# A Mamba scan: skip term on GpSimd, step sizes as logarithms in the decays, the turned input copied by ScalarE

## The diff under test

The matmuls with a diagonal matrix of D, which added the skip term to y in PSUM, are left out. GpSimd instead multiplies the turned x by D (`DXT`) and adds that to `Y2`, the state's part of y; VectorE then adds the sum to the part in PSUM. VectorE no longer multiplies the turned x by the step sizes: ScalarE copies it from PSUM as it is, and the step sizes go into the decays, as a logarithm added to the exponent (`NCS`) and as a factor on `DEC`. VectorE's update of the state moves between `Y2` and the sum of y.

```diff
                 def ssd(n, d):
-                    pe.wait_ge(b_dve[d], n * B_DVE + 3)
-                    for f in range(2):
-                        mm(PS[:, 4 * d + 2, 128 * f:128 * f + 128], V3[d][n % 2][:, f, :], Ddiag[:, d, f, :], start=True, stop=False,
+                    pe.wait_ge(b_dve[d], n * B_DVE + 2)
+                    pe.wait_ge(xt_copied[d], n + 1)
+                    for h in range(NH):
+                        mm(PS[:, 4 * d + 2, HP * h:HP * h + HP], LD[d][:, h, :], XDT[d][:, h, :], start=True, stop=True,
                            skip_group_check=True)
-                        for h in (2 * f, 2 * f + 1):
-                            mm(PS[:, 4 * d + 2, HP * h:HP * h + HP], LD[d][:, h, :], XDT[d][:, h, :], start=False, stop=(h % 2 == 1),
-                               skip_group_check=True)
...
+                def log_steps():
+                    act.wait_ge(c_dve, (b + 1) * C_DVE)
+                    A(TMP2, TMP2, ACT.Ln).then_inc(cs_act, 1)
+
+                def xt_copy(n, d):
+                    act.wait_ge(turned_pe[d], n + 1)
+                    act.wait_ge(ssd_pe[d], n)
+                    act.wait_ge(xdd_ready[d], 3 * n)
+                    A(XDT[d].rearrange("p h q -> p (h q)"), PS[:, 4 * d + 3, 192:448], ACT.Copy).then_inc(xt_copied[d], 1)
...
                 def half(n, d, left, c):     # ScalarE
                     before = n - 1 + d
+                    if left >= d:
+                        xt_copy(n + d, 1 - d)
                     if before > b * NK:
                         y_rest(before, 1 - d)
...
                 def decayed(n, d, c):        # GpSimd
-                    pool.wait_ge(b_dve[d], n * B_DVE + 2)
+                    pool.wait_ge(xt_copied[d], n + 1)
+                    pool.wait_ge(ssd_pe[d], n)
                     g_.tensor_tensor(XDD[d], XDT[d], DEC[:, d, c, :]..., ALU.mult).then_inc(xdd_ready[d], 1)
...
+                    g_.tensor_tensor(DXT[d], XDT[d], Dh[:, d, :, :].rearrange("p f j -> p (f j)").unsqueeze(2).to_broadcast([128, NH, HP]),
+                                     ALU.mult).then_inc(xdd_ready[d], 1)
+
+                def skip(n, d):
+                    pool.wait_ge(xdd_ready[d], 3 * n + 3)
+                    pool.wait_ge(b_dve[d], n * B_DVE + 3)
+                    g_.tensor_tensor(Y2[d], Y2[d], DXT[d], ALU.add).then_inc(skipped[d], 1)
...
                     if left >= d:
                         decayed(n + d, a, one(chunk(t + d, a)))
+                    skip(n, d)
...
+                g_.tensor_tensor(NCS, NCS, TMP2, ALU.add).then_inc(cs_pool, 1)
+                g_.tensor_tensor(DEC, DEC, DT, ALU.mult).then_inc(cs_pool, 1)
...
                 def inside(S, n, d, c):      # VectorE
-                    dve.wait_ge(turned_pe[d], n + 1)
+                    dve.wait_ge(xt_copied[d], n + 1)
                     S.did(v.tensor_copy(BT[d], PS[:, 4 * d + 3, 0:NST]))
-                    S.did(v.tensor_tensor(XDT[d], PS[:, 4 * d + 3, 192:448].rearrange("p (h q) -> p h q", h=NH), per_head(DT, d, c, HP), ALU.mult))
...
                     y = gated(S, n, d, c)
-                    S.settle()
+                    dve.wait_ge(xdd_ready[d], 3 * n + 2)
+                    S.did(v.tensor_tensor(ST[d][0:NST], PS[0:NST, 4 * d + 3, 0:256].rearrange("p (h q) -> p h q", h=NH), TS[d][0:NST], ALU.add))
+                    dve.wait_ge(skipped[d], n + 1)
                     S.did(v.tensor_tensor(XD[d], y[:, 0], Y2[d], ALU.add))
                     S.settle()
                     S.did(v.tensor_tensor(XD[d], XD[d], SZ[d].rearrange("p (h q) -> p h q", h=NH), ALU.mult))
-                    dve.wait_ge(xdd_ready[d], 2 * n + 2)
-                    S.did(v.tensor_tensor(ST[d][0:NST], PS[0:NST, 4 * d + 3, 0:256].rearrange("p (h q) -> p h q", h=NH), TS[d][0:NST], ALU.add))
```

More of the change, by code:

```diff
@@ L132, in hybrid_kernel @@
         DtB = sb("DtB", [128, 2, NH])
-        Dcol = sb("Dcol", [128, 2, 2])
-        Ddiag = sb("Ddiag", [128, 2, 2, 128])
+        Dj = sb("Dj", [128, 2, 2, 2])
+        Dh = sb("Dh", [128, 2, 2, 2])
+        DXT = [sb(f"DXT{d}", [128, NH, HP])[:, :, :] for d in range(2)]
         NormW = sb("NormW", [128, 2, 2])
@@ L304, in hybrid_kernel @@
         cs_rows = sem("cs_rows")
+        cs_pool = sem("cs_pool")
+        xt_copied = [sem(f"xt_copied{d}") for d in range(2)]
+        skipped = [sem(f"skipped{d}") for d in range(2)]
         bc_conv = [sem(f"bc_conv{d}") for d in range(2)]
@@ L339, in hybrid_kernel @@
         A_DVE = 33
-        C_DVE = 6
-        CS_PE, CS_ACT = 8, 6
+        C_DVE = 7
+        CS_PE, CS_ACT = 8, 7
         F_PE, F_ACT, F_DVE = 2, 7, 10
-        B_ACT, B_DVE = 3, 7
+        B_ACT, B_DVE = 3, 6
         E_DVE = 1 + 21
         E3_DVE = 4
-        N_PREP = 15
+        N_PREP = 12
         BC_STEPS = 4
-        N_LOADS = 19
+        N_LOADS = 20
         NPOOL, NDMA = len(POOL_TILES), len(DMA_TILES)
@@ L359, in hybrid_kernel @@
             "act": [(probs_ready, UNITS + 2), (pv_copied, 1)]
-                   + [(s[d], k) for d in range(2) for s, k in ((f_act, F_ACT), (b_act, B_ACT), (decays_act, 1))],
+                   + [(s[d], k) for d in range(2) for s, k in ((f_act, F_ACT), (b_act, B_ACT), (decays_act, 1), (xt_copied, 1))],
             "pool": [(pool_added, 1)]
-                    + [(s[d], k) for d in range(2) for s, k in ((bc_conv, BC_STEPS), (xdd_ready, 2))],
+                    + [(s[d], k) for d in range(2) for s, k in ((bc_conv, BC_STEPS), (xdd_ready, 3), (skipped, 1))],
             "dve": [(wide_done, 2), (m16_ready, 1), (mrow_hi, 1), (mrow_done, 1), (recip_done, 1),
@@ L386, in _ @@
             one(DtB[:], dtb.partition_broadcast(128))
-            one(Dcol[:], dskip)
+            for j in range(2):
+                one(Dj[:, j, :, :], dskip[64 * j].partition_broadcast(128))
             one(NormW[:], normw)
@@ L644, in running_sums @@
                 def running_sums():
-                    pe.wait_ge(c_dve, (b + 1) * C_DVE)
+                    pe.wait_ge(c_dve, b * C_DVE + 6)
                     for d, within in enumerate((LE, GE)):
@@ L693, in ssd @@
                 def ssd(n, d):
-                    pe.wait_ge(b_dve[d], n * B_DVE + 3)
-                    for f in range(2):
-                        mm(PS[:, 4 * d + 2, 128 * f:128 * f + 128], V3[d][n % 2][:, f, :], Ddiag[:, d, f, :], start=True, stop=False,
+                    pe.wait_ge(b_dve[d], n * B_DVE + 2)
+                    pe.wait_ge(xt_copied[d], n + 1)
+                    for h in range(NH):
+                        mm(PS[:, 4 * d + 2, HP * h:HP * h + HP], LD[d][:, h, :], XDT[d][:, h, :], start=True, stop=True,
                            skip_group_check=True)
-                        for h in (2 * f, 2 * f + 1):
-                            mm(PS[:, 4 * d + 2, HP * h:HP * h + HP], LD[d][:, h, :], XDT[d][:, h, :], start=False, stop=(h % 2 == 1),
-                               skip_group_check=True)
                     mm(PS[:, 4 * d + 2, 256:512], CCH[d][n % 2][0:NST, :], ST[d][0:NST].rearrange("p h q -> p (h q)"),
                        start=True, stop=True, skip_group_check=True)
-                    pe.wait_ge(xdd_ready[d], 2 * (n + 1))
+                    pe.wait_ge(xdd_ready[d], 3 * n + 1)
                     mm(PS[0:NST, 4 * d + 3, 0:256], BT[d], XDD[d].rearrange("p h q -> p (h q)"),
@@ L993, in half @@
                         front_z(n + d + 1, 1 - d)
-                for d in range(2):
-                    front(b * NK + 1, d)
+                front(b * NK + 1, 0)
+                log_steps()
+                front(b * NK + 1, 1)
                 decays_of_chunks()
@@ L1000, in _ @@
                         step(b * NK + 1, d)
+                xt_copy(b * NK + 1, 0)
                 front(b * NK + 2, 0)
                 front_z(b * NK + 2, 0)
+                act.wait_ge(cs_pool, (b + 1) * 2)
                 for d in range(2):
@@ L1152, in decayed @@
                 def decayed(n, d, c):
-                    pool.wait_ge(b_dve[d], n * B_DVE + 2)
+                    pool.wait_ge(xt_copied[d], n + 1)
+                    pool.wait_ge(ssd_pe[d], n)
                     g_.tensor_tensor(XDD[d], XDT[d], DEC[:, d, c, :].rearrange("p c h -> p (c h)").unsqueeze(2).to_broadcast([128, NH, HP]),
                                      ALU.mult).then_inc(xdd_ready[d], 1)
-                    pool.wait_ge(xdd_ready[d], 2 * n + 1)
+                    pool.wait_ge(b_dve[d], n * B_DVE)
                     g_.tensor_tensor(TS[d][0:NST], ST[d][0:NST], CD[0:NST, d, c, :].rearrange("p c h -> p (c h)").unsqueeze(2).to_broadcast([NST, NH, HP]),
                                      ALU.mult).then_inc(xdd_ready[d], 1)
+                    g_.tensor_tensor(DXT[d], XDT[d], Dh[:, d, :, :].rearrange("p f j -> p (f j)").unsqueeze(2).to_broadcast([128, NH, HP]),
[4 more added lines that the diff above has]
+                    g_.tensor_tensor(Y2[d], Y2[d], DXT[d], ALU.add).then_inc(skipped[d], 1)
                 def chunk(c, d):
```

(15 more changed lines are left out.)

## The computation

```python
def _mamba3(x, in_proj, conv_w, conv_b, A_log, dt_bias, D, norm_w, out_proj):
    ...
    xh, Bm, Cm = jnp.split(xbc, [D_INNER, D_INNER + D_STATE], axis=-1)
    xh = xh.reshape(b, l, NHEADS, HEADDIM)
    dt = jax.nn.softplus(dt + dt_bias)
    A = -jnp.exp(A_log)
    y = _ssd(xh, dt, A, Bm, Cm) + xh * D[None, None, :, None]
    yg = y.reshape(b, l, D_INNER) * jax.nn.silu(z)
    ...

def _ssd(xh, dt, A, Bm, Cm):
    xdt = xh * dt[..., None]
    dA = dt * A
    ...
    Lmat = jnp.exp(_segsum(dAc.transpose(0, 1, 3, 2)))
    Y_diag = jnp.einsum('bcln,bcsn,bchls,bcshp->bclhp', Cc, Bc, Lmat, xc)
    decay_st = jnp.exp(Acs[:, :, -1:, :] - Acs)
    states = jnp.einsum('bcln,bclh,bclhp->bchpn', Bc, decay_st, xc)
    ...
```

## Baseline

| what | value |
|---|---|
| time, median of 3 | 6089.07 us (6085.83 to 6089.3) |
| the profiled execution: time, and its span | 6086.44 us, 6084.5 us |
| TensorE (PE) busy over the span | 5641.6 us, 93% |
| VectorE (DVE) busy | 4737.2 us, 78% |
| GpSimd (POOL) busy | 4029.6 us, 66% |
| ScalarE (ACT) busy | 3983.8 us, 65% |
| in 40 us of one scan (1160 to 1200 us): PE, DVE, ACT, POOL busy | 39.84, 38.12, 27.91, 24.16 us |
| granted TensorE clock in that stretch | 1.00 |

### One profiled run, no edit

How to read it: one execution, slowest core, us unless ns; L and a number is a source line. 1 busy time by engine, 2 the same in 40 slices (tenths; PEclk the granted TensorE clock), 3 DMA queues, 4 the chain that set the end, 5 groups by cost and what they waited for, 6 DMA issues and landing times.

```text
span 6084.5 us, 86818 instructions
## 1 busy us (share of the span) xinstructions
PE 5641.6 (93%) x29244; PEld 2466.6 (41%) x29244; DVE 4737.2 (78%) x10456; ACT 3983.8 (65%) x8996; POOL 4029.6 (66%) x3037
## 2 busy tenths in 40 slices
PE   6999997997999998899799999889979999988997
PEld 1222225664322222566432222266642222226664
DVE  7888845997788883699688888369968888827985
ACT  1787885664288788566328787856642878775664
POOL 1788895553188889555319888955531988885553
PEclk7999997997799999799669999979976999998997
DMA  2455551000155555100015555500002555550000
GB/s 59 100 116 111 111 113 34 1 1 1 43 110 114 114 108 117 23 1 1 1 50 114 110 114 110 116 16 1 1 1 57 116 113 114 108 104 2 1 1 14
DMA packets 80940, 386.61 MB, mean 64 GB/s; under 512 B 20328, under 2 KB 33520, under 8 KB 39024
## 3 DMA queue, kind: packets, MB, share of 16 engines
q0 software_dynamic: 46080, 335.56, 26.1%
q1 hardware_dynamic: 34416, 45.50, 2.9%
HBM read 10.86 MB, written 8.39 MB: 3 GB/s over the span
## 4 chain that ended last, share of the span: by engine, by line
PE 74%; DVE 13%; ACT 4%; DMA 3%; POOL 3%; issue 2%; SPq 0%; ACTq 0%; POOLq 0%; DVEq 0%
PE PS L554 15%; PE PS L581 14%; PE PS L531 13%; DVE SM L1311 5%; PE PS L798 4%; PE PS L667 3%; PE PS L700 3%; PE PS L721 2%; PE PS L702 2%; PE PS L705 2%; PE PS L697 2%; ACT AR L891 2%; DVE XT L1529 2%; PE PS L690 1%; PE PS L680 1%
## 5 line engine op out<-in xcount | busy, mean ns | idle before, releaser
L891 ACT ACTIVATE AR<-PS,SM 128x512 f32<-128x512 f32 x4096 | 2486.4, 689 | 827.3 <-PE PS L581 799.0
L1311 DVE TENSOR_REDUCE SM<-PS 128x1 f32<-128x512 f32 x4096 | 2529.3, 681 | 377.7 <-PE PS L531 376.7
L531 PE MATMUL PS<-KST,QST 96*128 96x512 f16 x3072 | 1295.0, 424 | 21.6 <-issue 17.8
L1120 POOL TENSOR_TENSOR AR<-AR 128x2048 f32<-128x2048 f32 x304 | 1181.7, 3887 | 58.7 <-ACT AR L891 35.2
L1120 POOL TENSOR_TENSOR XH<-XH,AR 128x2048 f32<-128x2048 f32 x304 | 1178.3, 3876 | 59.0 <-ACT AR L891 35.3
L581 PE MATMUL PS<-QST,KST 98*128 98x512 f16 x3072 | 1134.9, 384 | 71.1 <-ACT AR L891 68.2
L554 PE MATMUL PS<-AR,XT 128*32 128x512 f32 x8192 | 1092.9, 606 | 15.8 <-ACT SM L876 14.8
L581 PEld LDWEIGHTS PS<-QST,KST 98*128 98x128 f16 x3072 | 287.7, 97 | 1068.8 <-ACT AR L891 877.4
L1145 POOL TENSOR_SCALAR AR<-AR,ConvW 128x128 f32<-128x128 f32 x512 | 304.7, 607 | 542.1 <-ACT AR L942 508.8
L531 PEld LDWEIGHTS PS<-KST,QST 96*128 96x128 f16 x3072 | 303.7, 99 | 574.6 <-DVE SM L1311 375.6
L1433 DVE SCALAR_TENSOR_TENSOR AR<-PS,ConvW,AR 128x128 f32<-128x128 f32 x1536 | 420.2, 343 | 44.6 <-ACT AR L944 32.6
(11 more groups left out here) (236 smaller groups left out, 8583.8 us busy)
## 6 DMA issues: line engine op xcount, KB each, us to landing
AR<-AR POOLq DMA_DIRECT2D x160, 1024.0 KB, 7.0
XH<-AR POOLq DMA_DIRECT2D x160, 1024.0 KB, 7.0
KST<-AR SPq DMA_DIRECT2D x96, 128.0 KB, 2.4
QST<-QS SPq DMA_DIRECT2D x288, 32.0 KB, 1.9
X<-x SPq DMA_DIRECT2D x16, 512.0 KB, 8.1
out<-AR SPq DMA_DIRECT2D x4, 2048.0 KB, 6.3
SM<-QS SPq DMA_DIRECT2D x96, 32.0 KB, 1.8
QST<-MR SPq DMA_DIRECT2D x48, 4.0 KB, 1.7
```

The lines of the kernel that those rows point to most:

```text
L531: mm(PS[:, c % NM, :], QST[t % 3][0:QROWS, h, 128 * qs:128 * qs + 128], KST[0:QROWS, h, kg * 512:kg * 512 + 512], start=True, stop=True).t ...
L891: A(PR[:, (t * NK + kt) % SLOTS, h, :], PS[:, SCORES + (t * UNITS + u) % NS, :], ACT.Exp, scale=SC[:, 2:3]).then_inc(probs_ready, 1)
L1120: g_.tensor_tensor(ACCP[t % 2], ACCP[t % 2], probs, ALU.add).then_inc(pool_added, 1)
L1311: v.tensor_reduce(MX[t % 2][:, h * 4 + qs, kg:kg + 1], PS[:, PLACE["max", t, n] % NM, :], AX.X, ALU.max).then_inc(wide_done, 1)
```

## Expected

The prediction took a ring without slack, 6.16 us a half, as the bound: 1.16 us more a half, 297 us over 256, less 15 for overlaps, plus 4 for logarithms: 6089 + 286 = 6375 us, range 6250 to 6440 us.

## On the chip

Slower: a run takes 6.4% more time than it did.

The kernel after took 6480.02 us (median of four executions) against 6089.18 us: slower by 6.4%, ratio 1.0639 with a 95% interval of 1.0618 to 1.066.

A forecast was written before the change was run, and what follows sets the result against it.

The forecast's parts named there:

- The add on the ring: GpSimd's add between Y2 and VectorE's add: 0.73 us for 128x256 floats, with two handovers 0.88 us a half.
- ring: In the scan, from one copy of the turned y to the next: 6.16 us a half, with no slack.
- each half: One chunk in one direction of the scan; there are 4 x 32 x 2 = 256 of them.
- the two handovers: Between VectorE and GpSimd around GpSimd's add: estimated at 0.15 us, within the add's 0.88 us.
- ScalarE's copy: Copy of the turned input, standing before the next tanh: said to enter the ring and hold ScalarE 0.28 us.
- The logarithms: Steps for the logarithms of the step sizes: 4 us added to the whole time.
- What leaves the ring's side: Skip matmuls, at most about 2 x 0.28 us of TensorE's chain, and VectorE's scaling, 0.42 us: neither between the two copies.
- the sum, 1.16 us a half: GpSimd's add with handovers, 0.88 us, and ScalarE's copy, 0.28 us, both on the ring: 297 us over 256 halves.
- 0.06 us for overlaps: Taken off each half for small overlaps: 15 us in all.

## Afterwards

### Why the prediction missed

The main cause of the measured 391 us is the skip term on GpSimd. With the skip term put back on TensorE, and the rest of the change kept, the kernel took 6065.66 us against 6480.02 with it on GpSimd, and 6092.36 us for the kernel before. It costs in three ways.

- **The add on the ring, forecast and found.** The prediction said that each half closes a ring (copy of the turned y, decays, tanh, silus, Y2, sum, turn, next copy) without slack, and that GpSimd's add between Y2 and the sum would lengthen it by 0.88 us. Y2 to the sum went from 0.46 to 1.32 us, 0.86 more: GpSimd's add took 0.72 us, and the two handovers, of which the prediction gave 0.15 us as an estimate without a row, 0.15 and 0.03 us. Between kernels: with the whole change, TensorE kept at work by repeated matmuls and the product with D left out, 6252.28 us, and with the skip term back on TensorE, so without the add too, 6065.66 us: 187 us. These two differ also in TensorE's matmuls and in where the state's update stands; by the timeline alone the add there is 1.24 - 0.46 = 0.78 us a half, 200 us over 256 halves.
- **The product with D, which the sum left out.** The prediction counted the add and the copy as all that enters the ring. GpSimd also multiplies by D, in its spare time, while VectorE takes the silus, whose two inputs both lie in SBUF. The silu of B takes 0.69 us beside that product and 0.28 us with no GpSimd product beside it. The product alone, with nobody reading it, put into the kernel with the skip term on TensorE, raised 6065.66 us to 6173.05; leaving it out of the change with TensorE kept at work lowered 6394.09 to 6252.28. The Trainium skill's page "SBUF — State Buffer", section "Who interferes with whom", says that a VectorE instruction with two SBUF inputs contends with a GpSimd instruction that reads SBUF. The trace agrees: VectorE's taps of the convolution, which take one input from PSUM, last 0.34 us beside GpSimd's work and 0.34 us without it.
- **The clock, which the sum left out.** The prediction took TensorE's speed as given. On the longer ring TensorE waits 1.70 us in a half at the upper clock, and the granted clock over the scan fell from 0.99 to 0.87, with stretches at 0.50. In the change 82 of 252 halves met such a stretch and took mostly 8.7 us, all the others 7.45. With two more matmuls a half in those waits the clock was 1.00 in mid-scan, only 12 halves were longer than 8 us, and the kernel took 6394.09 us instead of 6480.02: 86 us less. The Trainium skill's page "TensorE: Matmul & The Clock Gate", section "A second HAM failure mode: psum-queue depth-cycling", tells of a kernel whose engine paused briefly between groups of matmuls and whose clock swung between its two levels. This trace agrees, with swings between 0.50 and 1.00, though here it was VectorE's sum that TensorE waited for.

The other parts of the change:

- **ScalarE's copy: the size on the ring was right, the price was not its own.** The forecast of 0.28 us for the copy before the tanh measured 2.37 - 2.10 = 0.27 us. But with the copy the silus also come after GpSimd's products for the state, because the tanh is later and because GpSimd, which waits for the copy and no longer for VectorE's scaling, is some 0.3 us earlier. In the kernel before, the silu of B ran beside one of these products at 0.69 us. So the copy with the logarithms and without the skip term on GpSimd gained, 0.9955 of the time of before, where 0.27 us a half would have been a loss. Beside the skip term GpSimd's new product takes the place of the old one and the gain is gone: putting the copy back on VectorE saved 64 us (6416.07 us). This was overlooked too when the kernel with the skip term back on TensorE was forecast at 6200 us.
- **The logarithms** were put at 4 us; alone they measured 6089.98 against 6092.36 us, no difference.
- **What leaves the ring's side** (TensorE's skip matmuls, VectorE's scaling) did not shorten the ring, as forecast: from the sum to the copy of y it took 1.59 us before and 1.60 after, from the tanh to the silus 0.60 in both. No run takes these two out alone.

The step that failed is the sum, 1.16 us a half less 0.06 us for overlaps, on an unchanged clock: 286 us and a top of 6440 us. Two of its terms were put at nothing. The clock was one; it measured 86 us, and without it the time, 6394.09 us, lies inside the range. The silus were the other: from the silus to Y2 the ring grew from 1.41 to 1.56 us, 0.15 us a half. And no run shows the 0.06 us that was taken off. Over all halves the median interval went from 6.21 to 7.45 us, 1.24 us more where 1.10 were forecast.

That the kernel with TensorE kept at work is 302 us slower than before (6394.09 against 6092.36), near the forecast 286, is in part luck: the product's price (1.56 against 1.08 us from silus to Y2 with it and without it) and the copy's gain on the silus (1.41 to 1.09 us) were both left out, and they nearly cancel.

What stays open: how long or how frequent waits must be for the clock to fall. A wait of 0.84 us a half left it at 1.00 in mid-scan, one of 1.44 to 1.50 us (with the copy on VectorE) went with 0.90, one of 1.70 us with 0.87; nothing between was tried.

### What to carry to other kernels

In a loop in which several engines hand one another single buffers, look for the ring with no slack (the chain that must end before the same buffer can be used again) before looking at which engine is full: work taken from a full engine need not bring anything when it lies beside the ring, and a handover put on the ring costs its whole length (here 0.86 us a half). Work given to GpSimd "in spare time" has to be looked up against what VectorE does at that moment, above all instructions with both inputs in SBUF. And when a change makes TensorE wait in each turn, the granted clock is a term of the sum that has to be given a value: here waits of 1.70 us a half cost 86 us.

### What the runs showed of the hardware that was not expected

- A GpSimd product beside VectorE's 64x128 silu stretched it from 0.28 to 0.69 us, and both then ended within 0.15 us of each other. GpSimd's product suffered too: the 128x256 product with D took 0.85 us in the 244 halves in which it ran beside the first two silus, and 0.61 us in the 8 in which no VectorE instruction ran beside it.
- Two useless matmuls a half made a kernel faster, 6394.09 against 6480.02 us, by keeping the granted clock at its upper level.
- A handover from VectorE to GpSimd took 0.15 us (Y2's end at 1170.52 to 1170.67), the one back 0.03 us (1171.39 to 1171.42).
